# A vision-transformer tower on one core: small products of the second stage widened with zeros, and its step order redrawn one pair deeper

**Profiler page.** One profiled execution on the slowest core, in us unless ns is written; L12 is line 12 of the kernel. 1 busy time (PEld: TensorE's weight loads), 2 busy tenths in 40 slices (PEclk: granted clock), 3 DMA queues, 4 the chain that ended last, 5 costly groups with the idle time before them and its releaser, 6 DMA issues.

```text
span 1891.7 us, 43012 instructions
## 1 busy us (share of the span) xinstructions
PE 1790.1 (95%) x14156; PEld 1275.7 (67%) x14156; DVE 1433.2 (76%) x4903; ACT 1322.1 (70%) x3834; POOL 975.9 (52%) x978
## 2 busy tenths in 40 slices
PE   3799999999999999999969999999999999999976
PEld 3467667666766666676646677767776777677755
DVE  5476777677677767767736888888888888888863
ACT  0476777777677777767736788887888788878852
POOL 3544554554455445445024666666656665666542
PEclk7799999999999999999989999999999999999975
DMA  8256545655654565564200000000000000000000
GB/s 112 49 108 120 112 101 111 125 99 107 122 111 102 110 125 101 105 122 95 67 25 2 3 4 6 6 6 4 6 6 6 4 5 6 6 4 6 5 5 7
DMA packets 138779, 105.19 MB, mean 56 GB/s; under 512 B 45184, under 2 KB 125888, under 8 KB 138560
## 3 DMA queue, kind: packets, MB, share of 16 engines
q1 hardware_dynamic: 131376, 101.32, 27.5%
q10 hardware_dynamic: 7184, 1.14, 0.6%
HBM read 70.31 MB, written 32.11 MB: 54 GB/s over the span
## 4 chain that ended last, share of the span: by engine, by line
PE 84%; DVE 9%; ACT 2%; issue 2%; ACTq 1%; DMA 1%; POOL 1%; DVEq 0%; POOLq 0%; SPq 0%
PE bank L594 66%; PE bank L756 10%; PE bank L778 3%; DVE prob_t L1423 3%; PE bank L708 2%; DVE x_parts L1303 1%; DVE n L1423 1%; ACTq L1087 1%; DVE prob L1548 1%; ACT prob L1200 1%; PE bank L875 1%; DMA br_b<-in_L_ffn_br_dram 1%; PE bank L997 0%; PE bank L931 0%; ACT prob L1105 0%
## 5 line engine op out<-in xcount | busy, mean ns | idle before, releaser
L1105 ACT ACTIVATE prob<-bank,nmax 98x196 f32<-98x196 f32 x1024 | 421.4, 435 | 62.3 <-DVE nmax L1438 60.8
L497 POOL COPY hid<-x_sb 64x1568 f32<-64x1568 f32 x128 | 392.7, 3068 | 115.1 <-DVE y_a L1423 80.8
L1189 ACT ACTIVATE hid<-bank,b_c 128x392 f32<-128x392 f32 x512 | 279.3, 584 | 107.2 <-PE bank L594 106.8
L1438 DVE TENSOR_REDUCE nmax<-bank 98x2 f32<-98x392 f32 x512 | 264.6, 558 | 99.3 <-PE bank L594 99.2
L756 PEld LDWEIGHTS bank<-ident,prob 98*98 98x98 f32 x2048 | 178.9, 128 | 70.3 <-issue 35.8
L756 PE MATMUL bank<-ident,prob 98*98 98x98 f32 x2048 | 222.4, 252 | 0.9 <-DVE prob_t L1449 0.6
L1105 ACT ACTIVATION_READ_ACCUMULATOR prob<-bank,nmax 98x1 f32 x1024 | 222.7, 217 | 0.0
L594 PE MATMUL bank<-x_a,g_sb 64*98 64x196 f32 x2048 | 216.7, 340 | 6.1 <-ACT prob L1105 2.6
L594 PEld LDWEIGHTS bank<-x_a,g_sb 64*98 64x98 f32 x2048 | 159.6, 163 | 69.4 <-issue 54.7
L594 PE MATMUL bank<-x_parts,w_hi 128*128 128x392 f32 x512 | 198.4, 387 | 0.4 <-ACT hid L1189 0.3
L594 PE MATMUL bank<-hid,w_t 128*64 128x392 f32 x1024 | 198.1, 508 | 0.6 <-ACT hid L1189 0.6
(11 more groups left out here) (237 smaller groups left out, 3737.2 us busy)
## 6 DMA issues: line engine op xcount, KB each, us to landing
x_sb<-in_x_dram SPq DMA_DIRECT2D x192, 196.0 KB, 5.8
ctx_scratch<-ctx_sb SPq DMA_DIRECT2D x128, 196.0 KB
ctx_r<-ctx_scratch SPq DMA_DIRECT2D x64, 392.0 KB, 4.2
v_scratch<-v_lin SPq DMA_DIRECT2D x32, 98.0 KB, 2.1
v_tok<-v_scratch SPq DMA_DIRECT2D x64, 49.0 KB
out_dram<-ctx_sb SPq DMA_DIRECT2D x64, 49.0 KB
hid<-in_L_ffn_W_dram SPq DMA_DIRECT2D x1, 512.0 KB
hid<-in_L_ffn_W_dram ACTq DMA_DIRECT2D x1, 512.0 KB
```

Of the source, the lines that this page charges most:

```text
L497: nc.gpsimd.tensor_copy(dst, src[:, :, :, HALF_PX * half:HALF_PX * (half + 1)])\
L1105: last = nc.scalar.activation(prob[c][0:CH, n * TOK:(n + 1) * TOK], bank[b][0:CH, i * TOK:(i + 1) * TOK], ACT.Exp, bias=nmax[c][:, n:n + 1 ...
L1189: nc.scalar.activation(hid[:, ep % 2, q % 4, :], bank[q % 2][:, 0:PAIR], ACT.Relu, bias=b1_c[:, q:q + 1]).then_inc(S["relu_done"], 1)
L1438: V.tensor_reduce(nmax[c][:, n:n + 3:2], bank[slot_banks("q", j, s // 2)[k % 2]][0:CH, 0:PAIR].rearrange("p (n t) -> p n t", n=2), AX_X, A ...
```

**Old kernel.**

| | us |
|---|---|
| measured, median of 3 | 1891.78 |
| the profiled execution's own time | 1893.48 |
| its span | 1891.7 |
| TensorE matmul busy | 1790.1 (95%) |
| TensorE weight load busy | 1275.7 (67%) |
| VectorE busy | 1433.2 (76%) |
| ScalarE busy | 1322.1 (70%) |
| GpSimd busy | 975.9 (52%) |

**Reference program.**

```python
h = tok(x)                                  # patches @ W + b
h = h + attn0(layernorm(h))                 # 8 heads of 64, softmax over 196 tokens
h = h + moe(layernorm(h))                   # 8 experts 64->256->64, the best 2 per token
h = h + block1(layernorm(h))                # the block below
h = h + routed_ffn(layernorm(h))            # MLP added for the 97 best tokens alone

# block1, the part with the small products (8 heads, DH=32, KR=4)
xm = (layernorm(x) @ Wx + bx).reshape(b, n, 8, 32).transpose(0, 2, 1, 3)
q = softmax(xm @ Wq, axis=-1); k = softmax(xm @ Wk, axis=-2); v = xm @ Wv
kv = einsum('bhnr,bhnd->bhrd', k, v)        # 4 x 32 per head
attn = einsum('bhnr,bhrd->bhnd', q, kv).transpose(0, 2, 1, 3).reshape(b, n, 256) @ Wo + bo
fx = attn + x
out = gelu(layernorm(fx) @ W1 + b1) @ W2 + b2 + fx
```

**Change tried.** Operands are widened and padded with zeros, so that several small products span all 128 rows or columns of the array. The products of two heads in `l1_m` are made by one matmul, and the needed halves are copied out in two copies. The router's column of weights is got by turning full 98x98 tiles of which one column is read. The lists of all four engines in the second stage get a new order, with `DEPTH` 6 in place of 5.

```diff
-DEPTH = 5
+DEPTH = 6
...
-        pick_r = sb("pick_r", [C, EP, 2 * C], F32R)
+        pick_r = sb("pick_r", [128, EP, 2 * C], F32R)
...
-        comb2 = sb("comb2", [CH, G, C])
-        comb_t = sb("comb_t", [C, PAIR], F32R)
+        comb2 = sb("comb2", [CH, G, 2 * C])
+        comb_t = sb("comb_t", [128, PAIR], F32R)
...
-        q_t = sb("q_t", [C, 2, CH])
+        q_t = sb("q_t", [128, 2, CH])
...
-        m_bd = sb("m_bd", [C, 2, C])
+        m_bd = sb("m_bd", [128, 2, C])
...
-                    last = nc.tensor.transpose(bank[4][0:C, g_cols(g)], comb2[:, g, :], ident[0:CH, 0:CH])
+                    last = nc.tensor.transpose(bank[4][:, g_cols(g)], comb2[:, g, :], ident[0:CH, 0:CH])
...
-                mm2(bank[5][0:32, 0:PAIR], wqk_hi[:, 32:64], wqk_lo[:, 32:64], x_l1[:, :]).then_inc(S["l1_k"], 1)
+                mm2(bank[5][0:96, 0:PAIR], wqk_hi[:, 32:128], wqk_lo[:, 32:128], x_l1[:, :]).then_inc(S["l1_k"], 1)
...
-                for n in range(LH):
-                    last = mm(bank[5][0:C, 320 + n * 8:320 + (n + 1) * 8], u_w[:, n, :],
-                              kx[:, :, n * LR:(n + 1) * LR])
+                for i in range(LH // 2):
+                    last = mm(bank[5][:, 320 + i * 16:320 + (i + 1) * 16],
+                              u_w[:, 2 * i:2 * i + 2, :].rearrange("p e o -> p (e o)"),
+                              kx[:, :, 2 * i * LR:2 * (i + 1) * LR])
...
-                    last = nc.tensor.transpose(bank[7][0:CH, 400 + g:401 + g], w_b[0:1, g_cols(g)], ident[0:1, 0:1])
+                    last = nc.tensor.transpose(bank[7][0:CH, g * CH:(g + 1) * CH], w_b[:, g_cols(g)], ident[0:CH, 0:CH])
...
 # TensorE's list
+                at(6, l3_out)
+                at(1, turn_xm)
+                at(2, ff1, 7)
+                at(5, turn_l3)
                 at(4, l2_in, 0)
+                at(2, ff2, 2)
+                at(2, ff2, 3)
                 at(3, l1_kt)
-                at(2, ff2, 3)
                 at(1, gate_mm)
                 at(5, l3_w)
                 at(4, l2_in, 1)
                 at(1, ff1, 0)
+                at(2, moe_out)
                 at(3, l1_g)
-                at(2, moe_out)
                 at(5, l3_wi)
+                at(4, l2_out)
                 at(1, ff1, 1)
-                at(4, l2_out)
                 at(3, l1_qm)
                 at(1, ff1, 2)
+                at(1, turn_gate)
                 at(5, l3_in, 0)
-                at(1, turn_gate)
                 at(3, l1_mt)
                 at(1, ff1, 3)
                 at(1, spread_gate, 0)
                 at(3, l1_attn)
-                at(1, ff2, 0)
                 at(1, ff1, 4)
                 at(1, spread_gate, 1)
+                at(1, ff2, 0)
                 at(1, ff2, 1)
...
                 at(2, l1_q)
-                at(5, l3_out)
-                at(1, ff2, 2)
-                at(1, ff1, 7)
-                at(0, turn_xm)
-                at(4, turn_l3)
...
             def store_qm(j):
...
+                for e in range(2):
+                    V.tensor_copy(m_t[:, :, :, :].rearrange("p m (i e) r -> p e i m r", e=2)[:, e],
+                                  bank[5][e * C:(e + 1) * C, 320:384].rearrange("p (i m e r) -> p e i m r", i=4, m=2,
+                                                                                e=2)[:, e]).then_inc(S["l1_ms"], 1)
...
 # VectorE's list
+                at(3, k_max)
+                at(3, q_shift)
+                at(6, select_tokens)
+                at(6, add_b2)
+                at(4, lo_l2)
+                at(0, norm_stats, "m")
+                at(3, q_norm)
+                at(2, weigh, 2)
+                at(1, lo_xm)
+                at(5, lo_l3)
+                at(2, weigh, 3)
+                at(3, store_k_t)
                 at(3, k_norm)
...
+                at(2, norm_apply, "4")
                 at(5, rank_tokens)
-                at(2, norm_apply, "4")
                 at(3, norm_apply, "5")
+                at(2, lo_l1)
                 at(1, weigh, 0)
-                at(2, lo_l1)
                 at(1, weigh, 1)
-                at(5, select_tokens)
-                at(2, k_max)
                 at(4, norm_apply, "6")
-                at(2, q_shift)
-                at(5, add_b2)
-                at(3, lo_l2)
```

More of the change, by code:

```diff
@@ L115, in vit_tower @@
         ident2 = sb("ident2", [128, C])
-        pick = sb("pick", [C, EP, 2, C])
-        pick_r = sb("pick_r", [C, EP, 2 * C], F32R)
+        pick_r = sb("pick_r", [128, EP, 2 * C], F32R)
         tie_tok = sb("tie_tok", [CH, 2, TOK])
@@ L129, in vit_tower @@
         w2_t = sb("w2_t", [128, EP, 2, 128])
-        wqk_hi, wqk_lo = sb("wqk_hi", [128, 64], F32R), sb("wqk_lo", [128, 64], F32R)
+        wqk_hi, wqk_lo = sb("wqk_hi", [128, 128], F32R), sb("wqk_lo", [128, 128], F32R)
         wxa = sb("wxa", [128, 2, C + 1])
@@ L195, in vit_tower @@
         wtok_n = prob[0][0:C, 0:3 * PATCH * PATCH]
+        pick = prob[0][:, 768:768 + EP * 2 * C].rearrange("p (q r d) -> p q r d", q=EP, r=2)
         wq_n = prob[1][0:C, 0:2 * HEADS * C].rearrange("p (n c) -> p n c", n=HEADS)
@@ L226, in vit_tower @@
         k_t = sb("k_t", [CH, G, 32])
-        ql = sb("ql", [CH, G * LH, LR])
+        ql_wide = sb("ql", [CH, G * LH + 16, LR])
+        ql = ql_wide[:, 0:G * LH, :]
         qmax = sb("qmax", [CH, G * LH])
-        q_t = sb("q_t", [C, 2, CH])
+        q_t = sb("q_t", [128, 2, CH])
         kx = sb("kx", [C + 1, 2, 32])
-        m_t = sb("m_t", [C, 2, LH, LR])
-        m_bd = sb("m_bd", [C, 2, C])
+        m_wide = sb("m_t", [128, 2 * C])
+        m_t = m_wide[0:C, 0:C].rearrange("p (m n r) -> p m n r", m=2, n=LH)
+        m_bd = sb("m_bd", [128, 2, C])
         base2 = sb("base2", [CH, G, C])
@@ L558, in at @@
                         step(i - lag, *args)
[L560 to L574, removed]
+                at(3, sum_experts, 1)
+                at(3, sum_experts, 2)
+                at(3, sum_experts, 3)
+                at(1, rstd_pow, "m")
+                at(6, base_ffn)
+                at(3, rstd_pow, "3")
+                at(3, norm_apply, "3")
+                at(3, rstd_pow, "4")
+                at(4, rstd_pow, "5")
+                at(5, rstd_pow, "6")
+                at(4, base_mlp)
+                at(1, norm_apply, "m")
+                at(6, route)
+                at(6, finish_pair)
+                at(3, base_attn)
             run_lagged(pool, NP, DEPTH, body)
@@ L946, in l1_qt @@
                 wait_apart(pe, S["pe_waits"], S["l1_qlink"], QLINKS * (j + 1))
-                q = ql[:, :, :].rearrange("p (c n) r -> p c (n r)", c=2)
+                q = ql_wide[:, :, :].rearrange("p n r -> p (n r)")
                 for c in range(2):
-                    last = nc.tensor.transpose(bank[5][0:C, c * CH:(c + 1) * CH], q[:, c, :], ident[0:CH, 0:CH])
+                    last = nc.tensor.transpose(bank[5][:, c * CH:(c + 1) * CH], q[:, c * C:c * C + 128],
+                                               ident[0:CH, 0:CH])
             def l1_m(j):
-                for n in range(LH):
-                    last = mm(bank[5][0:C, 320 + n * 8:320 + (n + 1) * 8], u_w[:, n, :],
-                              kx[:, :, n * LR:(n + 1) * LR])
+                for i in range(LH // 2):
+                    last = mm(bank[5][:, 320 + i * 16:320 + (i + 1) * 16],
+                              u_w[:, 2 * i:2 * i + 2, :].rearrange("p e o -> p (e o)"),
+                              kx[:, :, 2 * i * LR:2 * (i + 1) * LR])
                 last.then_inc(S["l1_m"], 1)
             def l1_mt(j):
-                wait_apart(pe, S["pe_waits"], S["l1_ms"], j + 1)
-                nc.tensor.transpose(bank[5][0:C, 384:384 + C], m_t[:, :, :, :].rearrange("p m n r -> p (m n r)"),
-                                    ident[0:C, 0:C]).then_inc(S["l1_mt"], 1)
+                wait_apart(pe, S["pe_waits"], S["l1_ms"], 2 * (j + 1))
+                nc.tensor.transpose(bank[5][:, 384:512], m_wide[:, :], ident[:, :]).then_inc(S["l1_mt"], 1)
             def l1_attn(j):
@@ L1194, in store_comb @@
                 at_least(act, S["cb_ready"], EP * j)
-                nc.scalar.activation(comb_t[:, :], bank[4][0:C, 0:PAIR], ACT.Copy).then_inc(S["comb_stored"], 1)
+                nc.scalar.activation(comb_t[:, :], bank[4][:, 0:PAIR], ACT.Copy).then_inc(S["comb_stored"], 1)
             def store_gate(j, ep):
@@ L1258, in at @@
                         step(i - lag, *args)
-                at(1, relu, 11)
-                at(5, l3_gelu, 1)
-                at(2, k_bias_add)
+                at(3, hi_l2)
                 at(1, store_gate, 3)
                 at(1, relu, 12)
-                at(3, hi_l2)
                 at(1, relu, 13)
                 at(2, k_exp)
+                at(1, relu, 14)
                 at(2, q_exp)
-                at(1, relu, 14)
                 at(1, relu, 15)
@@ L1287, in body2 @@
                 at(4, l3_gelu, 0)
+                at(0, store_gate, 1)
                 at(0, relu, 8)
```

(31 more changed lines are left out.)

**Estimate beforehand.** TensorE was taken to bound the second stage, busy 196.38 of 200 us. Of 17 us from the k wait, part returns, leaving 10 us net: 1882 us, range 1866 to 1898; widening within 3 us, loop ends some 3 us either way.

**Effect.** The edit saved 2.3% of the run time.

The changed kernel takes 1848.6 us (1847.62 to 1849.76, four runs) against 1891.86 us of the runs of before beside it: ratio 0.9769, 95% interval [0.9757, 0.9781].

The account below looks back on a forecast made before the run.

Parts of the forecast that it names:

- The products themselves give little, no more than 0.1 us per pair: Second stage, TensorE: widening narrow products loses or gains at most 0.1 us per pair, 3 us in all.
- The new order takes away the 0.52 us wait of the k product, worth up to 17 us: Second stage: VectorE makes the k product's low part about 0.6 us earlier; all 0.52 us is worth 17 us over 32 pairs.
- Part of it comes back as another short wait, 10 us net: Second stage: VectorE's list is nearly full, so part of the 17 us returns as another wait; 10 us net.
- The deeper loop costs or saves some 3 us at the ends: Last 42 us, where waits for other engines rule: one more loop round can cost or save some 3 us.
- The clock is full in the steady stretch, so fuller products can't raise it there: Second stage's steady stretch: granted clock already 1.00, so fuller products can't raise it; 0.50 in the last 42 us.
- The strongest way to the other side: Earlier gate's turn or MLP output waits 0.7 us per pair, k wait kept: some 1902 us; slower given 0.15.

**Why the prediction was wrong.**

The change took 43 us off 1891.9; 1882 us, with 1866 to 1898 as range, had been forecast.

**The main cause that was missed: the stream of matmuls loses time where it passes between products on 64 of the array's rows and products on all 128.** The widened and zero-padded products alone, in the old order, made the kernel 22 us faster (1891.6 to 1869.4). The clearest single case: padding the product that spreads the gate, four times per pair, from 64 to 128 rows with zeros, with nothing computed more or less and the order untouched, gave 12 us (1891.6 to 1879.5). The same product put back on 64 rows in the changed kernel cost 6.6 us (1848.6 to 1855.2, with runs up to 6 us from that median), and 0.91 us per pair in TensorE's stream (the starts of its matmuls taken one after the other, less the recorded waits), 0.23 us per product on average. For the other narrow products, the head products and turns above all, the split of the gain was not tried one by one. In the trace, the weight load of a product between its likes starts within 0.01 us of the matmul before it and is hidden (0.18 us from start to start for 392 columns); the load of the 64-row product begins 0.27 us after that start and the one behind it 0.37 us, and three steps of 0.18 us become 0.28, 0.37 and 0.28, so that one narrow product costs 0.39 us where both neighbours are wide. The Trainium skill, TensorEngine Tiling (Array Packing), Key Properties, says that changing the tiling mode, not just the tile, drains TensorE. The trace agrees for the passages between 64 and 128 rows, with the 0.39 us above; for the passage from a 32-column product to a full one it shows no cost, 0.18 us as between equals. That the delay is this drain is inferred from the late loads; what inside the array causes it no run shows.

**"The products themselves give little, no more than 0.1 us per pair".** This is the step that failed. It was near for the products' busy times: a head product of double width costs 124 ns for two of 69, a full turn of the router's weights 130 for 88, which makes 0.06 us more per pair in all. It was wrong to take a product's price from its own group of rows. The price lay in the gaps on both sides, and those were counted as busy, partly in the neighbours' groups, because the modelled ends of matmuls cover them. By starts, the widening alone took 1.0 us per pair out of TensorE's stream, ten times the bound of 0.1.

**"The new order takes away the 0.52 us wait of the k product, worth up to 17 us".** Right. Moving VectorE's low part of the k product's input ahead of the first weighing, alone in the kernel before, gave 14 us (1893.0 to 1879.0), with a period (the time per pair) of 26.50 us for 27.00 and no recorded wait left. The whole new order and depth with the old narrow products gave 21 us (to 1870.6).

**"Part of it comes back as another short wait, 10 us net".** The prediction took 7 us off the gain of the order for this. New waits came, but they were paid out of a saving that had not been forecast. TensorE's stream per pair fell by 1.84 us, from 26.48 to 24.64; waits for VectorE rose from 0.52 to 1.09 us, so the period fell by 1.27. With the widening alone, 1.0 us of stream became 0.63 us of period. The wait is that of the turn of `y_2`, the rows that VectorE normalises for the MLP of `block1`: in the kernel before as in the changed one the turn starts 0.15 us after VectorE has ended `y_2`, so what TensorE saves ahead of it counts only as far as `y_2` comes sooner too. It ended 16.80 us behind the gate product before, 16.48 with the widening alone and 16.42 with the whole change; the order alone brought it no sooner (16.89), nor did the spread product alone (16.82).

**The order saves stream time as well.** The expert output products, 64 columns wide, stand in two runs per pair in place of four, and take 5.57 us in place of 5.87. Making one such pair of neighbours in the kernel before saved 0.15 us in these products and no time (ratio 1.0005, interval 0.9996 to 1.0014), because the turn behind it waited for VectorE that much longer. The whole new order with narrow products took off 7 us more than the one move of the low part (21 and 14 us). Of the 7.6 us between their profiled spans 1.9 lie in the last 26 intervals between pairs, 3.4 in the first five and 1.9 behind the last, so the steady stretch, where the neighbours stand, gave 1.9 us of it; how that splits between them and the rest of the order no run shows.

**"The deeper loop costs or saves some 3 us at the ends".** More than that came at the ends: of the 45.7 us between the two profiled spans, 8 us lie in the first five intervals between pairs and 4.6 us behind the last gate product. This is not all the loop's doing. Some 3 us of the 8 are, by estimate, a spell of 6.8 us at granted clock 0.50 that the kernel before has in its third interval and the changed kernel has not, and the clock is 0.50 for the last 75 us before and the last 67 after. No run separates the depth.

**"The clock is full in the steady stretch, so fuller products can't raise it there".** Right: 1.00 before and after there, and 0.50 in the last 40 us of both. The spell at 0.50 at the start of the second stage was left out of the forecast.

**The strongest way to the other side,** a wait of 0.7 us at the gate's turn or at the MLP's output with the k product's wait kept (1902 us), did not come: in the steady stretch the changed kernel has no wait at either, and that of the k product is gone. The wait that grew was that of the turn of `y_2`, 0.88 us, and the gate product waits 0.2 us.

**What to carry to other kernels.**

Where TensorE's stream is the limit, read small products by the starts of their neighbours, not by their own busy time: a product on fewer rows or columns can cost more in the gaps around it than in itself, and zeros up to the full array can be cheaper. If a narrow product has to stay, putting it next to others of its shape shortens the stream. Then look at the next engine: here VectorE took back 0.2 to 0.9 us per pair of what TensorE saved, and time freed ahead of such a wait is worth nothing. A steady 0.15 us from the end of VectorE's instruction to the start of the matmul that needs it gives such a hold away, even where no wait is listed.

**What the runs showed of the hardware.**

- A 64-row product of 392 columns made the stream 0.39 us longer where its neighbours used all rows: starts 0.28, 0.37 and 0.28 us apart in place of 0.18 each. Averaged over the four of a pair, with neighbours that were partly narrow themselves, padding it in the kernel before gave 0.14 us each (0.17 with the wait hidden under a modelled end) and narrowing it in the changed kernel cost 0.23 us each.
- The expert output products (64 columns, 392 streamed) took 1.47 us for eight between other shapes and 2.79 us for sixteen in one run: 0.15 us less for one run fewer.
- Products of 32 and of 96 columns on 128 rows were followed by a full one after 0.18 us, as if they were full.
- A TensorE that is 98% busy can hold waits that the list of waits does not show: with the two expert blocks side by side, 0.16 us sat under the modelled end of a matmul, and showed only as 0.37 us between two starts in place of 0.21.
- With the granted clock at 0.50 eight expert output products took 2.81 us in place of 1.47. That spell of 6.8 us, at the start of the second stage, was in the kernel before and not in the changed one.
